# Identity transposes in four of TensorE's waits in a gated cross-attention and mixture-of-experts kernel

### What does this kernel compute?

```python
def reference(x, ctx, g_xattn, g_ffn, Wq, Wk, Wv, Wo, bo, router_w, w1, w2):
    x = x + tanh(g_xattn) * xattn(layernorm(x), ctx, Wq, Wk, Wv, Wo, bo)   # softmax(q k^T / 8) v, then Wo, bo
    x = x + tanh(g_ffn) * ffn(layernorm(x), router_w, w1, w2)
    return x

def ffn(x, router_w, w1, w2):
    probs = softmax(x @ router_w)
    expert = argmax(probs); gate = probs[expert]
    pos = cumsum(onehot(expert)) - 1              # place within the expert, dropped from 1024 on
    expert_in[expert, pos] += x * (pos < 1024)
    expert_out = gelu(expert_in @ w1) @ w2
    return expert_out[expert, pos] * gate * (pos < 1024)
```

### What was edited?

A helper issues transposes of the identity into a PSUM bank that nobody reads at that time. It is called in four places, each time with no semaphore to set. In the expert block each of three calls first waits for what last reads bank 0 and for one of GpSimd's low parts.

```diff
+def keep_clock(pe, bank, ident, count):
+    for _ in range(count):
+        pe.transpose(bank[:, 0:P], ident[:, :], ident[:, :])
...
         pe.wait_ge(consts_shaped, 1)
+        keep_clock(pe, psum[:, 7, :], ident, 16)
         pe.wait_ge(ctx_loaded, 32)
...
             ins.then_inc(x0T_ready, 1)
+        keep_clock(pe, psum[:, 7, :], ident, 36)
...
                     if what == "norm" and not cur:
                         if n == 0:
+                            keep_clock(pe, psum[:, LAST, :], ident, 36)
                             pe.wait_ge(exp_done, UNITS * NG)
...
         for t in range(TILES):
             transposes(0, t)
+        for t in range(TILES - 1):
+            pe.wait_ge(xb_lo, 2 * (t + 1))
+            pe.wait_ge(t_step, 4 * (t + 1))
+            pe.wait_ge(xb_sums_lo, t + 1)
+            keep_clock(pe, psum[:, 0, :], ident, 16)
         up(0, 0)
```

### What did one profiled run look like?

The page is one execution under the profiler, slowest core; times in us unless marked ns, Lnnn a source line. Parts: engine busy times, 40 slices in busy tenths (PEclk is TensorE's granted clock), DMA queues, the critical chain, the costliest instruction groups (busy, mean ns, idle before and its releaser), DMA issues. The chain is left out here.

```text
span 2982.7 us, 47653 instructions
## 1 busy us (share of the span) xinstructions
PE 2875.5 (96%) x14553; PEld 2418.7 (81%) x14553; DVE 1838.0 (62%) x3546; ACT 1547.7 (52%) x4091; POOL 1330.8 (45%) x1268
## 2 busy tenths in 40 slices
PE   7899999999999999999984999999999999999998
PEld 6788888888888888888873888878788887878886
DVE  5567677776677776776755474655647474554733
ACT  4555555555555555555533555555555555555553
POOL 2333333433334333333325646565564746565552
PEclk9999999999999999999996999999999999999999
DMA  8212021111111121111112333332433333333322
GB/s 282 51 57 57 26 75 61 42 56 51 52 58 42 56 67 41 53 49 50 43 43 66 120 114 106 109 130 77 130 110 120 111 107 120 99 117 96 121 75 71
DMA packets 166138, 246.72 MB, mean 83 GB/s; under 512 B 37241, under 2 KB 82529, under 8 KB 165911
## 3 DMA queue, kind: packets, MB, share of 16 engines
q1 hardware_dynamic: 148631, 197.09, 21.0%
q0 software_dynamic: 17408, 48.48, 5.2%
HBM read 186.69 MB, written 60.75 MB: 83 GB/s over the span
## 5 line engine op out<-in xcount | busy, mean ns | idle before, releaser
L1212 POOL TENSOR_TENSOR probs<-exp_scores,inv_sums 128x512 f32<-128x512 f32 (+1 forms) x512 | 349.2, 704 | 821.0 <-PE psum L665 463.4
L32 PE MATMUL psum<-wh,hT 128*128 128x512 f32 x3072 | 714.9, 390 | 0.0
L32 PEld LDWEIGHTS psum<-wh,hT 128*128 128x128 f32 x3072 | 574.6, 188 | 118.9
L32 PE MATMUL psum<-xb,wa 128*128 128x512 f32 x2688 | 628.7, 391 | 25.9 <-POOL xb L1851 9.9
L32 PEld LDWEIGHTS psum<-xb,wa 128*128 128x128 f32 x2688 | 504.2, 188 | 140.5 <-ACT p_copy L1549 14.4
L859 ACT ACTIVATE exp_scores<-psum,neg_max 128x154 f32<-128x154 f32 x1024 | 384.3, 392 | 77.3 <-DVE neg_max L966 75.0
L32 PE MATMUL psum<-wo,attnT 128*128 128x512 f32 x1536 | 414.3, 405 | 1.4 <-DVE attnT L948 1.4
L32 PE MATMUL psum<-xT,wq 128*128 128x512 f32 x1536 | 382.5, 397 | 7.2 <-PEq L105 5.8
L32 PEld LDWEIGHTS psum<-xT,wq 128*128 128x128 f32 x1536 | 288.0, 189 | 76.1 <-issue 6.0
L32 PEld LDWEIGHTS psum<-wo,attnT 128*128 128x128 f32 x1536 | 270.6, 189 | 47.9 <-DVE attnT L948 1.8
L32 PE MATMUL psum<-probsT,values 128*128 128x512 f32 x1152 | 282.3, 399 | 0.3
(11 more groups left out here) (186 smaller groups left out, 4079.4 us busy)
## 6 DMA issues: line engine op xcount, KB each, us to landing
w_raw<-in_L_ffn_w_dram SPq DMA_DIRECT2D x256, 256.0 KB, 2.9
x_in<-in_L_ffn_w_dram SPq DMA_DIRECT2D x64, 512.0 KB, 4.7
x_in<-in_x_dram SPq DMA_DIRECT2D x16, 1024.0 KB, 5.3
partial<-in_x_dram SPq DMA_DIRECT2D x64, 256.0 KB, 2.8
x_dram<-x SPq DMA_DIRECT2D x16, 1024.0 KB, 5.1
out_dram<-x SPq DMA_DIRECT2D x16, 1024.0 KB, 7.2
keys_dram<-stage SPq DMA_DIRECT2D x4, 1232.0 KB, 7.2
keys<-keys_dram SPq DMA_DIRECT2D x32, 154.0 KB, 3.1
```

What stands on the lines that cost most here:

```text
L32: ins = pe.matmul(out, stationary(s), moving(m), start=first and n == 0, stop=last and n == len(PASSES) - 1, skip_group_check=added)
L1212: ins = pool.tensor_tensor(probs[:, cols].rearrange("p (h n) -> p h n", n=wide)[:, :, 0:n], exp_scores[:, u % 2, :, first:first + n], inv_ ...
```

### What were the times without the change?

| what | value |
|---|---|
| time, median of 3 | 2982.47 us (2982.4 to 2982.93) |
| profiled execution | 2984.4 us, span 2982.7 us |
| TensorE busy | 2875.5 us, 96% of the span |
| mean granted clock | 0.985 |
| `ident` set up on GpSimd | 2.40 us, for 0.29 us |
| context landed, first transpose | 6.48 us |
| 16 transposes ahead of the first border | from 62.56 us, 1.97 us |
| 16 router matmuls of an earlier group | from 230.96 us, 1.85 us |
| four low parts of the first expert's sums on GpSimd | from 1603.57 us, 9.41 us |

### Did it help?

Run time stayed within half a per cent, down by 0.26%.

The kernel with the four fills took 2974.61 us (median of 11 runs, 2972.26 to 2978.87) against 2982.93 us before (11 runs, 2979.05 to 2986.13): a ratio of 0.9974, 95% interval 0.9966 to 0.9982, that is 8.3 us less, 5.4 to 10.1 by the interval. The two profiled executions differ by more, 11.6 us of span (2982.7 to 2971.1), so one pair of traces overstates the parts.

What follows compares the result with a forecast made beforehand. TensorE at full clock bounds most of the span, but it waits and then runs slow at both borders and the first pair; 2.0 + 4.7 + 2.1 + 0 = 8.8 us, less 0.8, gives 2974.5 us, range 2971.5 to 2978.

Steps and rivals of the forecast that it cites:

- Second border: 36 transposes fill the 4.57 us wait; at full clock 16 transposes and two router halves save 1.5 + 1.6 + 1.6 = 4.7 us.
- First pair: Ahead of the first expert pair, fills of 16 between GpSimd's low parts keep the clock up; 42 matmuls save 2.1 us.
- First border: The fill ends before the border opens, the clock stays up; queries, scores and first probabilities come 2.0 us earlier.
- Context: 16 transposes fit before the context lands at 6.48 us; loads and VectorE set the later setup, so the gain counts 0.
- The other side: Fills at half clock overrun first border by 2 us, second by 3.5, pair by 1.5; only 2.1 won back: 2987.4 us.

### Why the prediction hit the total, and which of its steps missed

The main cause: the fills keep TensorE's granted clock at 1.00, 2.4 GHz, where it stood at 0.50, 1.2 GHz, on work that the rest of the kernel waits for. With every fill left in place but cut to one column, the kernel took 2982.82 us, a ratio of 1.0000 (0.9991 to 1.0009) to the kernel before; with the full fills 2974.61 us, 0.9974 (0.9966 to 0.9982). Calls, waits and places were the same in both, but the short fills kept TensorE less busy (at the second border 1.94 us instead of 4.09). The short ones are 272 instructions in the trace instead of 136, so later instructions do not lie alike; from the second expert pair to the end, though, the kernel took 1356.9 us before, 1356.1 with the full fills and 1356.2 with the short ones, so no gain comes from there. The Trainium skill says it of this engine on its page "TensorE: Matmul & The Clock Gate" (What's actually happening): "the default state is throttled, and activity releases the throttle." The runs agree, by the 9.8 us against 11.2 to 12.4 of the first expert pair's 42 matmuls with and without a busy TensorE ahead of them.

The predicted 2974.5 us and the measured 2974.61 agree so closely by luck. The mechanism is right, but two steps of the sum missed, and one was sized too high: 3.5 us that were counted as nothing stand against 2.0 and 1.4 us that the traces do not show.

- Second border, forecast 4.7 us: the mechanism is right and the size is its upper end. From the first norm transpose to the last copy of the logits the traces show 10.74 us before and 5.88 with the four fills, 4.9 less. (The sum allowed 1.5 us for the 16 transposes; 3.65 less 1.97, the rows that it used, is 1.7.) But with the fill the clock sagged once in the second router half (7.08 us), as the prediction had allowed, and without it the clock came back by itself in two kernels of six (7.78 in both). The mean gain of the traces is 3.3 us. With this border's fill alone cut to one column the kernel took 2978.34 us, 3.7 more than with all, though the intervals of the two ratios overlap.
- First pair, forecast 2.1 us: right. With the fills 9.77 to 9.80 us in three kernels, without them 11.22 to 12.36 in five; 2.0 us by the means. The fills did not hold the pair up: with them alone the pair began 18.99 us after the first gather transpose, before 18.95.
- First border, forecast 2.0 us: missed, it gave nothing that the runs show. The step that failed is that a fill of 4 us with 1.8 to 2.1 us of idle time after it keeps the clock up for the queries. In two of the three kernels with this fill the first 12 queries took 4.58 and 4.59 us, in four of the five without it 4.33 to 4.66. In the third they took 3.03 us, and then the clock fell twice within the next 35 us, which gave 2.7 us back. Over the 12 queries there and the 12 and 18 matmuls that sagged later, the excess over 3.06, 3.04 and 4.38 us is 1.5, 3.1 and 2.7 us with the fill, and 1.3 to 3.6 without.
- Context, forecast 0: missed, it is worth about 3.5 us. The step that failed is "the loads and VectorE set the later setup". They do, but they are not independent of TensorE: in the kernel's program VectorE splits most weights only after it has emptied the key banks listed ahead of them, and each store of keys and most loads of weights wait for VectorE. With the clock up, the 108 matmuls of the first keys (grant 1.00 at 14 to 16 us, 0.50 in the kernel before) took 15.5 us instead of 17.05 to 18.12 and began 0.8 to 1.1 us sooner, and the fourth quad's began at 28.9 to 29.3 us in the three kernels with this fill, at 31.6 to 34.3 in the five without. The lead was kept up to the border: the first query began at 66.5 to 68.1 us against 70.1 to 72.1, with no overlap. The time alone could not have settled it: with the context's fill only, the kernel took 2981.64 us, 2.1 less than the kernel before took beside it, a ratio of 0.9994 (0.9985 to 1.0004).
- The other side, fills at half clock that run beyond their waits: it did not come. Some fills did run slow (the 16 ahead of the context took 3.60 us, and the first of the three groups ahead of the pair ran at a grant of 0.50, where 1.97 us a group was counted), but they ended in time. At the second border the fill took 4.09 us and ended with 0.64 us left; ahead of the pair 0.29 us was left.

Two kernels lost some 13 us in the expert loop, mainly for another reason than the clock. With 36 transposes at one border only, the kernel took 2996.66 and 2995.30 us, and TensorE waited 10.0 and 9.7 us in five of the six turns of the expert loop, all but the first, with no releaser, five matmuls behind the loop's head. Each of these ten waits ends 1.2 to 1.5 us after a 16 KB load of the instruction queue has landed, a load that began 0.2 to 1.3 us behind the head. In two turns of each kernel the clock fell behind the wait, which cost 1.6 us more each time. Of the other kernels three have no such loads in the middle turns: the kernel before (which has one wait of 1.2 us without a releaser, in the last turn, with loads around it), the one with 48 transposes at the pair alone, and the one with short fills at the second border. The three others, the full change among them, have as many loads as the slow ones, and one behind the head too, but in the 6 us ahead of the head they have two (4.5 to 5.3 and 2.7 to 3.1 us ahead) where the slow ones have one, and they do not wait. So the loss goes with when the loop's instructions are loaded. That this hangs on where they come to lie is inferred, and why 36 added instructions give the bad order stays open, as no run moved the loop alone. The page "Runtime: NRT & Kernel Launch" of the Trainium skill (Instruction fetch mechanics) says that a taken branch whose target isn't at hand must fetch its instructions before it goes on; the loads around these waits, in every turn but the first, fit it.

### What carries over to other kernels?

Where one engine's work is slowed ahead of a chain of loads, ask what that chain's program order makes it wait for before counting the gain as nothing: here first keys that ended 2.4 us sooner (26.81 against 29.18) were worth about 3.5 at the end of the setup. Let a fill reach as close to its work as it can: those that ended 0.6 us ahead or less paid, while the one that ended 1.8 us or more ahead left the clock up in one kernel of three. That is no sharp rule, as the first keys ran at full clock in three kernels after 2.81 us of idle time. To tell activity from placement, keep the calls and shrink their columns; count the instructions in the trace all the same, as a call can become two.

### What did the runs show of the hardware that was not expected?

- The clock can fall while TensorE is at work: with the four fills, at 67 to 68 us, it went from 1.00 to 0.50 with the engine busy all of that microsecond, after 2.14 us of idle time. The same instructions up to there gave 4.59 us for 12 queries in this kernel and 3.03 in the one whose fills are short at the second border only. The Trainium skill notes on "TensorE: Matmul & The Clock Gate" (What's actually happening) that how many matmuls run slow at a kernel's start differs from run to run of the same kernel; these two traces show such a difference at a later place, between two kernels that are alike up to it.
- The clock can also come back by itself: 16 router matmuls without a fill took 3.42 us in four kernels and 2.09 in two.
- 36 added instructions far ahead of a loop cost 13 us in it (1370.45 us against 1356.9 from the second expert pair on), 136 cost nothing (1356.1). The waits follow loads of the instruction queue by 1.2 to 1.5 us.
- The granted clock that a trace shows in its first microseconds can be off: at 14 to 16 us the kernel with the first border's fill alone shows 1.00 with 9 key matmuls in it, the full change 1.00 with 16. The durations decide there.
